# A two-layer graph network with layer norms, rewritten: unrolled over groups of 4, 4, 4, 2 and 2 batches, weights centred ahead, layer norm moved behind the mixing, and four products of zeros at the start

**Profile.** How to read it: one execution, slowest core, us unless ns; L and a number is a source line. 1 busy time by engine, 2 the same in 40 slices (tenths; PEclk the granted TensorE clock), 3 DMA queues, 4 the chain that set the end, 5 groups by cost and what they waited for, 6 DMA issues and landing times.

```text
span 428.2 us, 6512 instructions
## 1 busy us (share of the span) xinstructions
PE 399.0 (93%) x2015; PEld 345.9 (81%) x2015; DVE 247.9 (58%) x846; ACT 188.1 (44%) x494; POOL 133.5 (31%) x140
## 2 busy tenths in 40 slices
PE   4999999999999999997999999979999999999760
PEld 3779887759888898995888999967898999977760
DVE  5775263453235856682276666651557666828994
ACT  1633322244225545446235446462255555435754
POOL 1122202005521432355313253255113322740451
PEclk9999999998999999998999999998999999999986
DMA  6400101001100010223000102220000000010011
GB/s 222 143 2 1 51 0 50 2 2 47 51 0 2 0 53 0 75 73 101 0 0 0 50 0 73 73 90 11 0 0 0 1 24 24 2 51 0 2 50 49
DMA packets 15509, 14.71 MB, mean 34 GB/s; under 512 B 1380, under 2 KB 10852, under 8 KB 15480
## 3 DMA queue, kind: packets, MB, share of 16 engines
q1 hardware_dynamic: 15192, 14.33, 10.7%
q10 hardware_dynamic: 288, 0.07, 0.1%
HBM read 10.20 MB, written 4.19 MB: 34 GB/s over the span
## 4 chain that ended last, share of the span: by engine, by line
PE 83%; DVE 8%; issue 3%; ACT 2%; DMA 2%; POOL 1%; SPq 1%; DVEq 0%; ACTq 0%; POOLq 0%
PE left L248 13%; PE left L249 13%; PE left L250 13%; PE right_pair L248 8%; PE right_pair L249 8%; PE right_pair L250 8%; PE wide L248 3%; PE wide L249 3%; PE wide L250 3%; DVE res L767 2%; DMA x_in<-in_x 2%; PE tail L250 1%; PE tail L249 1%; PE tail L248 1%; PE turn L958 1%
## 5 line engine op out<-in xcount | busy, mean ns | idle before, releaser
L515 POOL TENSOR_TENSOR adapt<-adapt 128x256 f32<-128x256 f32 x28 | 20.8, 742 | 88.6 <-ACT adapt L439 88.3
L693 DVE TENSOR_TENSOR Z<-right_pair,x_in 128x128 f32<-128x128 f32 x64 | 18.6, 290 | 51.2 <-ACT Z L398 51.2
L492 POOL TENSOR_TENSOR y0T_lo<-xt_in,y0T_hi 128x512 fp32r<-128x512 f32 x16 | 21.0, 1310 | 76.7 <-ACT y0T_hi L383 76.7
L396 ACT ACTIVATE Z_hi<-right_pair 128x128 fp32r<-128x128 f32 x64 | 17.4, 272 | 50.9 <-PE right_pair L250 50.9
L485 POOL TENSOR_TENSOR x_lo<-x_in,x_hi 128x512 fp32r<-128x512 f32 x16 | 20.7, 1291 | 56.3 <-ACT x_hi L375 56.3
L409 ACT ACTIVATE sd<-mv,eps_c 128x4 f32<-128x4 f32 x32 | 9.5, 297 | 58.1 <-DVE mv L714 58.1
L248 PE MATMUL left<-Z_hi,A3T_hi 128*128 128x512 f32 x64 | 26.6, 416 | 4.6 <-DVE Z L702 4.6
L439 ACT ACTIVATE adapt<-tail,a 128x256 f32<-128x256 f32 x56 | 23.4, 468 | 13.5 <-PE tail L250 13.5
L702 DVE TENSOR_TENSOR Z<-left,Z 128x512 f32<-128x512 f32 x16 | 10.9, 690 | 31.5 <-PE left L250 25.4
L415 ACT ACTIVATE outb<-res,nb,r 128x128 f32<-128x128 f32 x64 | 26.0, 482 | 5.9 <-DVE nb L730 5.9
L767 DVE SCALAR_TENSOR_TENSOR res<-wide,s,res 128x256 f32<-128x256 f32 x56 | 27.1, 484 | 2.0
(11 more groups left out here) (215 smaller groups left out, 1185.9 us busy)
## 6 DMA issues: line engine op xcount, KB each, us to landing
x_in<-in_x SPq DMA_DIRECT2D x16, 256.0 KB, 2.8
xt_in<-in_xT SPq DMA_DIRECT2D x16, 256.0 KB, 3.3
out<-outb SPq DMA_DIRECT2D x16, 256.0 KB, 2.5
x<-in_adj SPq DMA_DIRECT2D x4, 256.0 KB, 4.1
wp<-in_W SPq DMA_DIRECT2D x1, 192.0 KB, 4.8
wp_more<-in_W SPq DMA_DIRECT2D x1, 128.0 KB, 4.9
wp<-in_W SPq DMA_DIRECT2D x1, 128.0 KB, 6.3
bias_out<-in_bout SPq DMA_DIRECT2D x1, 128.0 KB, 6.1
```

Source lines behind the costliest of these rows:

```text
L396: nc.scalar.activation(Z2[0][:, t, b * D:(b + 1) * D], bank[:, 2 * D:3 * D], ACT.Copy)
L492: nc.gpsimd.tensor_tensor(yT[0][1][:, b % 2, :], xt_in[:, b, :], f32(yT[0][0][:, b % 2, :]), ALU.subtract).then_inc(xts_low, 1)
L515: nc.gpsimd.tensor_tensor(parts[:, 0, :, :], parts[:, 0, :, :], parts[:, 1, :, :], ALU.add).then_inc(adapt_sum, 1)
L693: v.tensor_tensor(Z0[:, t, b, :], bank[:, 0:D], x_in[:, b, t * D:(t + 1) * D], ALU.add).then_inc(inner_base, 1)
```

**Starting point.**

| quantity | value |
|---|---|
| median of 3 executions | 430.45 us (430.32 to 432.56) |
| span of the profiled execution | 428.2 us |
| TensorE busy | 399.0 us (93%) |
| VectorE busy | 247.9 us (58%) |
| ScalarE busy | 188.1 us (44%) |
| GpSimd busy | 133.5 us (31%) |
| chain that ended last, by engine | PE 83%, DVE 8%, issue 3%, ACT 2%, DMA 2% |

**Computes.**

```python
def L0(x, adj, alpha, w, d, fc_w, fc_b):
    x0 = x
    h = einsum('bnd,ed->bne', x, fc_w) + fc_b
    a = sigmoid(alpha)[:, None]
    w_eff = w * clip(d, 0, 1) @ w.T
    for _ in range(8):
        ah = einsum('nm,bmd->bnd', adj, h)
        h = h + (a * 0.5 * (ah - h) + h @ w_eff - h + x0) / 8
    return h

def L1(x, adj, nv1, nv2, W, b):
    adaptive = softmax(relu(nv1 @ nv2), axis=1)
    outs = [x]
    for m in (adj, adj, adaptive):
        x1 = x * m.sum(axis=1)[None, :, None]
        outs += [x1, x1 * m.sum(axis=1)[None, :, None]]
    return concatenate(outs, axis=2) @ W + b

x = layernorm(x + L0(x, ...))      # (x - mean) / sqrt(var + 1e-5)
x = layernorm(x + L1(x, ...))
```

**Modification.** The loop is gone: every stage is written out with constant numbers, and the groups have 4, 4, 4, 2 and 2 batches. A group's y1 and y2 stand between the stages of the group before. The adjacency is loaded twice, as it is and transposed ("adjP", "adjT"), and divided by the gate, so that only the diagonal is added before y1; the gate is put back as a factor of xT, of A and of A3. The coefficient matrices and W are centred over the output features, so that rows have mean zero: the norms take a square (ScalarE) and a sum (VectorE), rows are turned unscaled, and the first norm's deviation enters as a factor of the bias and in the second norm. The residual x is part of the coefficients. The softmax's product has its three parts stacked in 96 rows. TensorE multiplies a tile of zeros four times at the start. The diff, cut to its core:

```diff
-    G = B // GB
+    SIZES = (4, 4, 4, 2, 2)
+    G = len(SIZES)
...
-        STEADY = [("sqrt",), ("splitx", 0), ("O1", 0), ("O1", 1), ("O1", 2), ("O1", 3), ("y1", 0),
-                  ("y2", 0), ("O2", 0), ("splitxT", 0), ("stat1", 0), ("O2", 1), ("stat1", 1),
...
+        def second(g):
+            p, n = g - 1, STARTS[g]
+            head = [
+                ("O1", p, 0), *late_setup(g, 0), ("O1", p, 1), *late_setup(g, 1), ("O1", p, 2), *late_setup(g, 2),
+                ("O1", p, 3), *late_setup(g, 3),
+                ("y2", n), *ahead(n), ("O2", p, 0), ("O2", p, 1), ("sq1", p, 0), ("T", p, 0), ("ss1", p, 0),
+                ("R", n, 0), *turned_next(n), ("sq1", p, 1), ("sd1", p, 0), ("O2", p, 2), ("ss1", p, 1), ("T", p, 1),
...
+                    ("ss2", p, 2), ("R", n + 3, 0), *turned_next(n + 3), ("nr2", p, 2), ("R", n + 3, 1), ("W", p, 3, 1),
+                    ("R", n + 3, 2), ("y1", n + 4), ("sq2", p, 3), ("R", n + 3, 3), ("ss2", p, 3), ("nr2", p, 3)]
...
+        ORDER = FIRST + [stage for g in range(1, G) for stage in second(g)] + LAST
...
-        def run(engine, stages):
-            for stage in FIRST:
...
-            with engine.Fori(1, G) as g:
...
+        def run(stages):
+            for stage in ORDER:
                 if stage[0] in stages:
+                    stages[stage[0]](*stage[1:])
...
+            load_x(0)
+            for t in range(NT):
+                load(t)
+            load_x(1)
+            for t in range(NT):
+                sp.dma_start(A[:, t, :], adjP[:, t, :]).then_inc(adj_loaded[t], 16)
...
+            def square1(g, u):
...
+                nc.scalar.activation(sq[:, 0, 0:nb, :], unit(h, g, u), ACT.Square).then_inc(sq1_done, 1)
...
+            def split_xT(n):
+                xt = xt_in[:, n % GB, :]
...
+                nc.gpsimd.tensor_tensor(xt, xt, gi_row[:, :], ALU.mult).then_inc(xts_scaled, 1)
...
+            v.memset(idle, 0.0).then_inc(idle_set, 1)
...
+            def sum1(g, u):
...
+                v.tensor_reduce(ss[0][:, u, 0:nb], sq[:, 0, 0:nb, :], AX.X, ALU.add).then_inc(ss1_step, 1)
...
+            pe.wait_ge(idle_set, 1)
+            for _ in range(4):
+                pe.matmul(wide[:, 0, :], idle[:, 0:P], idle, start=True, stop=True)
...
             def bias_part():
...
                 for t in range(NT):
-                    for j in range(I3):
-                        rows = 2 * NV if j else NV
-                        last = pe.matmul(wide[:, 1, t * D:(t + 1) * D], Vrow[0:rows, j, t * P:(t + 1) * P],
-                                         Qrow[0:rows, j, :], start=j == 0, stop=j == I3 - 1)
+                    last = pe.matmul(wide[:, 1, t * D:(t + 1) * D], Vrow[:, t * P:(t + 1) * P], Qrow[:, :],
+                                     start=True, stop=True)
...
             def turned(g, u):
-                q = NT * (g - 1) + u
-                pe.wait_ge(x2_ready, q + 1)
-                if u:
-                    pe.wait_ge(x2T_low, q)
+                q = NT * g + u
+                pe.wait_ge(left_drained, left_at[("O2", g, u)] + 1)
+                if q:
+                    pe.wait_ge(hT_low, q)
```

More of the change, by code:

```diff
@@ L31, in graph_resnorm_kernel @@
     GB = 4
-    G = B // GB
+    SIZES = (4, 4, 4, 2, 2)
+    G = len(SIZES)
+    STARTS = [sum(SIZES[:g]) for g in range(G + 1)]
+    PLACE = [(g, b) for g in range(G) for b in range(SIZES[g])]
     RANK = nv1T.shape[0]
@@ L40, in graph_resnorm_kernel @@
     NV = 4
-    VROW = (3, 1, 2)
+    KS = 32
+    MIX = 3
+    STAT = 2
+    NORM1 = 3
+    NORM2 = 4
     ctx = ExitStack()
@@ L81, in graph_resnorm_kernel @@
         U = [sb(f"U_{part}", [P, NT, GB * D], F32R) for part in ("hi", "lo")]
[L82 to L89, removed]
+        hs = sb("hs", [P, 4, GB, D])
+        h = hs[:, 0:2, :, :]
+        sq = hs[:, 2:4, :, :]
+        hT = [sb(f"hT_{part}", [P, 2, GB, D], F32R) for part in ("hi", "lo")]
+        late = sb("late", [P, 4, GB, D])
+        res = late[:, 0:2, :, :]
+        outb = late[:, 2:4, :, :]
+        adapt = [sb(f"adapt{i}", [P, 2, 2, D]) for i in range(2)]
+        ss = [sb(f"ss{l}", [P, NT, GB]) for l in (1, 2)]
+        var = [sb(f"var{l}", [P, NT, GB]) for l in (1, 2)]
+        root = [sb(f"root{l}", [P, NT, GB]) for l in (1, 2)]
+        inv = [sb(f"inv{l}", [P, NT, GB]) for l in (1, 2)]
+        quo = [sb(f"quo{l}", [P, NT, GB]) for l in (1, 2)]
+        sd = [sb(f"sd{l}", [P, NT, GB]) for l in (1, 2)]
+        r2 = sb("r2", [P, NT, GB])
         alpha_in = sb("alpha_in", [P, NT])
@@ L241, in y_use @@
-        def y_use(i, b, g):
-            order = FIRST if isinstance(g, int) and g == 0 else STEADY
-            ys = [s for s in order if s[0] in ("y1", "y2")]
-            return len(ys) * g + ys.index((f"y{i}", b))
+        sq1_done, ss1_step, rt1_done, sd1_step = map(sem, ("sq1_done", "ss1_step", "rt1_done", "sd1_step"))
+        turn_made, hT_high, hT_low = map(sem, ("turn_made", "hT_high", "hT_low"))
+        wide_made, mixed, tail_taken, adapt_sum, res_full = map(
+            sem, ("wide_made", "mixed", "tail_taken", "adapt_sum", "res_full"))
@@ new lines, in places, with mix_set @@
+        def places(*names):
+            return {stage: i for i, stage in enumerate(s for s in ORDER if s[0] in names)}
+        left_at = places("y1", "y2", "O1", "O2")
+        y_at = places("y1", "y2")
+        w_at = places("W")
+        free_left = left[left_at[("O2", L, 2)] % 2]
+        MIX_BANKS = [(wide, tail[:, :].rearrange("p (t c) -> p t c", t=2)),
+                     (right_pair, free_left[:, :].rearrange("p (t c) -> p t c", t=2))]
+        def mix_set(g, u):
+            return u % 2 if g == L else 0
@@ new lines, in mix_before, with places_of, unit, earlier @@
+        def mix_before(g, u, at):
+            return at - 1 if g == L and u else at
+        CP_READY = {p: 1 if p == 1 else 2 if p == 2 else 3 if p < 5 else 4 for p in range(1, STEPS)}
+        def places_of(g, u):
+            return {(u % 2, 0), (u % 2, 1)} if SIZES[g] == GB else {(u // 2, u % 2)}
+        def unit(tile, g, u):
+            return tile[:, u % 2, :, :] if SIZES[g] == GB else tile[:, u // 2, 2 * (u % 2):2 * (u % 2) + 2, :]
+        def earlier(q):
+            mine = places_of(*divmod(q, NT))
+            return max((o for o in range(q) if places_of(*divmod(o, NT)) & mine), default=None)
@@ L294, in _ @@
+            load_xT(1)
+            sp.wait_ge(nv_zeroed, 2)
+            for part in range(3):
+                rows = slice(KS * part, KS * part + RANK)
+                sp.dma_start(nv_in[0][rows, :], nv1T).then_inc(nv_loaded, 16)
+                sp.dma_start(nv_in[1][rows, :], nv2).then_inc(nv_loaded, 16)
+            for n in (2, 3):
+                load_x(n)
+                load_xT(n)
             w_rows = W.rearrange("(m d) e -> d m e", d=D)
             sp.dma_start(wp[:, 0:3, :], w_rows[:, 0:3, :]).then_inc(wp_loaded, 16)
+            sp.wait_ge(cp_made, 1)
@@ L308, in _, with next_x, next_xT, store @@
-            for i in range(2):
-                sp.wait_ge(slot_free[i], 16 * (1 + G * NT // 2))
+            sp.dma_start(bias_in[:, :], bout).then_inc(bout_loaded, 16)
+            def next_x(n):
+                if n - 2 + GB < B and n >= 2:
+                    load_x(n - 2 + GB)
+            def next_xT(n):
+                if n - 1 + GB < B and n >= 1:
+                    load_xT(n - 1 + GB)
+            def store(g, u):
+                q = NT * g + u
+                sp.wait_ge(out_ready, q + 1)
+                sp.dma_start(out_v[:, STARTS[g]:STARTS[g + 1], u, :],
+                             unit(outb, g, u)).then_inc(stored[q % NT], 16)
@@ L311, in _ @@
+            run({"splitx": next_x, "splitxT": next_xT, "nr2": store})
+            for n in range(B - 2, B):
+                if n + GB < B:
+                    load_x(n + GB)
+            for i in range(NT):
+                sp.wait_ge(stored[i], 16 * G)
         @block.scalar
@@ L413, in scale @@
[L413 to L422 removed]
+                act.wait_ge(left_drained, left_at[("O1", g, t)] + 1)
@@ new lines, in root2 @@
+            def root2(g, u):
+                act.wait_ge(ss2_step, STAT * (NT * g + u + 1))
+                nc.scalar.activation(root[1][:, u, 0:SIZES[g]], var[1][:, u, 0:SIZES[g]], ACT.Sqrt,
+                                     scale=1.0 / (4 * D)).then_inc(rt2_done, 1)
+            def scale2(g, u):
+                q = NT * g + u
+                act.wait_ge(nr2_step, NORM2 * (q + 1))
+                o = earlier(q)
+                if o is not None:
+                    act.wait_ge(stored[o % NT], 16 * (o // NT + 1))
+                for b in range(SIZES[g]):
+                    last = nc.scalar.activation(unit(outb, g, u)[:, b, :], unit(res, g, u)[:, b, :], ACT.Copy,
+                                                scale=r2[:, u, b:b + 1])
+                last.then_inc(out_ready, 1)
@@ new lines, in _ @@
```

(193 more changed lines are left out.)

891 lines of the change are left out of this document (461 added, 430 removed), and 28 rows, old and new, of tables (FIRST, LAST, STEADY).

**Outcome.** New time over old: 0.9845, so faster.

The changed kernel takes 423.56 us (median of 4, 423.30 to 423.93) beside 430.38 us (median of 4, 428.71 to 432.56) for the kernel before: the ratio is 0.9845, with a 95% interval of 0.9809 to 0.9882. It is faster by 6.8 us, where 22.5 us had been forecast.

What follows compares the result with a forecast made beforehand. TensorE was taken to bound the kernel nearly everywhere, with VectorE pacing the end. The sum was 430.5 - 3.5 (start) - 4 (setup products) - 6 (loop turns) - 9 (tail) = 408 us, between 399 and 419 us.

Steps and rivals of the forecast that it cites:

- the loop: At two loop turns: outer product's 2.31 us wait and slow products cost some 8 us; the unrolled order should save 6.
- the tail: After the last outer product: two-batch last group, layer norm moved; about 8 of 16 us idle go, plus 1 to 2 slow-clock.
- The start: First adjacency product: with the transposed copy loaded it can start at about 9 us, 3 to 4 us earlier; 3.5 summed.
- The setup's products: Setup: ten-row softmax products become one three-part pass, twelve gate-bias products become four; an estimated 4 us saved.
- The zeros: Zero products at the start: said to fill time in which TensorE waited for loads; no term in the sum.

**Why the prediction was wrong on the size.**

The direction was right and the size was not: 408 us was forecast, 399 to 419 as the range, and 423.56 us was measured, against 430.38 us before.

**The main cause of what was gained is the loop.** With the loop of the kernel before written out and nothing else changed, it took 422.8 us (its four runs 422.4 to 426.5), as fast as the whole rewrite (423.6 us). At each of the two backward turns VectorE's sequencer stood still for 2.8 us at the loop's branch, just when it had to drain the first outer product; TensorE filled its two banks, waited 2.3 us, and then multiplied for some 3 us at half clock, products 0.43 us apart instead of 0.23. Each turn cost about 4.0 us (89.4 us from group to group with the loop, 85.3 to 85.6 us without). The forecast had this term from the right rows but put the wait down to the order of the stages and gave it 6 us; it is 8 us, and it goes in the old order too. That the term came out with the right sign is luck: the rewrite removed the loop along with the order. The Trainium skill, "Runtime: NRT & Kernel Launch", section "Instruction fetch mechanics", says that a taken branch whose target lies outside the fetched window has to fetch the page by DMA before the engine can go on. By that rule the pause belongs to the backward branch; the trace agrees in that there is no pause at the loop's exit and that one packet of an instruction queue moved inside each pause (195.5 to 196.5 us and 285 to 286 us). It is no proof: in the unrolled kernel such a packet moved without a pause at the second of these places (279.5 to 281 us), so what VectorE waited for stays open. Nor is the branch slow on every engine: GpSimd, ScalarE and TensorE went on 0.2 to 0.3 us behind it.

**The step that failed is the tail.** The forecast took TensorE's 16 us of idle time behind the last outer product and let 8 of them go, with 1 to 2 us of slow clock, because the last group has two batches instead of four and its layer norm no longer stands between the outer product and the turn. The idle time went from 16.3 to 15.2 us. The term was too large from the start: of the 16.3 us only 1.6 were waits of the turn for the layer norm, and 11.3 lay behind the end of the last product, where they could go only if the closing steps shrank. They did not: 12.1 of the 15.2 us that are left lie there. The rows are the waits of the turn and the last product of the kernel before, and the last product of the changed kernel:

```profile
PE turn L958 <- ACT x L415: 1.6, 2, 0.9
```

```profile
416.64 0.28 PE L250 MATMUL left<-WP_hi,x2T_lo 128*128 128x256 f32 x1
```

```profile
409.37 0.41 PE L296 MATMUL left<-WP_hi,hT_lo 128*128 128x256 f32 x1
```

The tail did become shorter, 22.2 us instead of 34.1, but by work: TensorE is busy in 7.0 us of it instead of 17.8, and that work runs earlier, in a stretch that TensorE fills, where it costs its full time. Moving work out of a tail saves only the waits between it. With four equal groups in the changed kernel the time was 424.3 us instead of 423.6: the small groups take 4 us of waiting out of the tail and put 3.5 us into the stages ahead. From the third group's first outer product on, where one loop turn of 4.1 us went, the whole change gained only 1.4 us, so that the last groups and the tail together lost 2.7 us. The small groups are not the reason, since with equal groups the same stretch lost 3.2 us; which part of the rewrite it was, was not taken apart.

What is left of the tail does not scale with the batches. From the last product on, the chain of waits of the changed kernel is a row of short steps, in which the norm of each node tile follows that of the one before:

```profile
414.26 0.21 ACT root L535
...
414.49 0.18 DVE inv L933
...
414.69 0.35 DVE quo L935
...
415.06 0.17 DVE sd L938
...
415.26 0.18 DVE r L940
...
415.46 0.53 ACT late L545 x2
...
416.06 0.20 ACT root L535
```

VectorE's steps on 128 x 2 numbers take 0.17 to 0.18 us (quo takes 0.35 here and 0.17 in the tile behind), and those on 128 x 4 in the kernel before took 0.16 to 0.18 us where nothing held them up. So half the batches leave each of these steps as long as it was. From the start of the last product to the end the kernel before took 11.6 us, and the changed one takes 12.5 us; with four batches in its last group it takes 13.7 us, so that halving the batches is worth some 1.2 us here.

**The start went the other way.** The forecast gained 3.5 us because the transposed adjacency is loaded and TensorE need not turn it. The first product does come 2.7 us earlier (9.99 instead of 12.65 us), but the inner products start 3.0 us later (42.65 instead of 39.68 us). The step from "the first product starts earlier" to "everything behind it does" failed: the setup is now a chain from that load over VectorE and ScalarE, in which TensorE waits. When only the 256 KB load of the gate row was moved behind the adjacency, the adjacency came 1.2 us earlier, and so did the inner products (by 1.3 us) and the end of the span (by 1.2 us). When the first products of the feature matrix were moved ahead of y1, where the kernel before has them, TensorE's wait of 1.4 us vanished and the inner products came 0.8 us later still. The rest of the 3.0 us was not taken apart.

**The setup's products were right, and too small by a clock term.** 4 us had been forecast for softmax and gate-bias products; from the inner products to the first outer product the change gained 6.4 us, 5.7 us of it from these: two of the four softmax products at 1.05 us were taken at 0.24 and two went behind, and the gate bias went from 2.9 to 0.8 us. The forecast had nothing for the clock: behind the gate-bias products, whose 24 records of four or eight rows kept TensorE busy for 2.9 us, the kernel before ran ten products at half clock, 0.32 us apart instead of 0.17, which cost some 1.5 us; the changed kernel does not. Against these 7.2 us, some 0.8 were lost elsewhere in the stage. With the softmax products alone put back the kernel took 426.1 us, 2.6 us more. But 2.4 us were lost again in the next group, where the late half of the softmax and the centring of W stand on VectorE ahead of a drain: TensorE waits 1.4 us there, and from the first of the four outer products to what follows them it is 13.2 us instead of 11.2 (the two softmax products that went behind are 0.5 us of it). So the net of 4.0 us meets the forecast's 4 by chance.

**The zeros** were rightly given nothing: without them the kernel took 423.2 us.

So the sum by stages, in us: start +3.0, setup products -6.4, late setup +2.4, loop -3.9 and -4.1, last groups and tail +2.7: together -6.3, the difference of the spans.

**What to carry to other kernels.**

Before a rewrite is priced, its smallest separable part is worth pricing alone: here a loop of three turns was worth as much as the whole rewrite gained, and the chain of waits named its line. In a tail, count idle time, not length, and part it at the last product: what lies behind that goes only if the closing steps shrink with the data, and short steps on a few numbers did not. A first product that starts earlier gains nothing until the chain that the later ones wait for starts earlier as well.

**What the runs showed of the hardware.**

A loop's backward branch held VectorE's sequencer for 2.76 and 2.79 us, although the loop's own instructions (L257) show 0.06 to 0.07 us on either side of the gap; GpSimd, ScalarE and TensorE were at their next instruction of the same line 0.2 to 0.3 us behind the branch. A wait of TensorE of 2.3 us at a loop turn was followed within 0.8 us by some 3 us at half clock, with products of 512 columns 0.43 us apart. The same came behind 2.9 us of products of four or eight rows, with no wait at all (granted clock 0.53 over the next 3.6 us), and not behind 0.8 us of products of 96 rows (1.00). Four products of zeros from 1.46 us on brought the first real ones, behind a wait of 2.9 us, to 0.23 us apart, where without them the first y1 ran at 0.43 us throughout; the kernel was no faster for it (423.6 us with them, 423.2 us without). On VectorE, steps on 128 x 2 and on 128 x 4 numbers both took 0.16 to 0.18 us.
